# Moving GpSimd's piece of the drive table behind the recurrent unit's new state

### Which function is being tuned?

```python
def derivative(q, p, drive, coupling, bias):
    dq = q - q**3 / 3 - p + drive + tanh(q) @ coupling.T + bias
    dp = 0.08 * (q + 0.7 - 0.8 * p)
    return dq, dp
# per step: four derivatives, then q and p are advanced and clipped; q is the step's output
x = x + oscillator(cond, cond, x, coupling, bias)

def cell(h, x):                      # GRU
    gi, gh = x @ W_ih + b_ih, h @ W_hh + b_hh
    r, z = sigmoid(gi_r + gh_r), sigmoid(gi_z + gh_z)
    n = tanh(gi_n + r * gh_n)
    return (1 - z) * n + z * h
x = x + gru(cond, x)
x = x + linear_sampling(x, cond)     # weights of two neighbours, built as a matrix "hat"
x = x + block_attention_then_layernorm(x)
```

### What was edited?

The call of `late_drive(t)` moves from between `zh` and `un` to behind `hB`. The pieces themselves, their steps and all other operations stay as they are.

```diff
@@ keep(t) @@
                 nc.gpsimd.tensor_tensor(zh[:, :], zg[:, :], hB[:, :], ALU.mult).then_inc(zh_ready, 1)
-                late_drive(t)
                 if t < T:
                     pool.wait_ge(zc_ready, u + 1)
                     pool.wait_ge(n_ready, u + 1)
                     nc.gpsimd.tensor_tensor(un[:, :], zc[:, :], ng[:, :], ALU.mult).then_inc(un_ready, 1)
                     pool.wait_ge(zh_ready, u + 1)
                     pool.wait_ge(un_ready, u + 1)
                     nc.gpsimd.tensor_tensor(hB[:, :], zh[:, :], un[:, :], ALU.subtract).then_inc(hB_ready, 1)
+                    late_drive(t)
```

### What did one profiled run look like?

The page is one execution under the profiler, slowest core; times in us unless marked ns, Lnnn a source line. Parts: engine busy times, 40 slices in busy tenths (PEclk is TensorE's granted clock), DMA queues, the critical chain, the costliest instruction groups (busy, mean ns, idle before and its releaser), DMA issues.

```text
span 188.8 us, 18750 instructions
## 1 busy us (share of the span) xinstructions
PE 171.1 (91%) x8061; PEld 120.9 (64%) x8061; DVE 144.2 (76%) x783; ACT 132.0 (70%) x589; POOL 130.6 (69%) x344
## 2 busy tenths in 40 slices
PE   7496999999999999999999999999999989997900
PEld 6383777667666776667776677767666766556700
DVE  2544788888888888888888888888888885416795
ACT  5333678888778888887888788878777889434620
POOL 3523567888888888888888788887667772563392
PEclk9969999999999999999999999999999999999995
DMA  5901304230003000300110020005600000000006
GB/s 137 359 27 61 114 3 132 80 111 0 0 3 111 0 0 3 111 0 2 59 54 0 2 99 14 0 3 141 192 2 0 0 2 5 5 0 0 0 0 222
DMA packets 5080, 9.69 MB, mean 51 GB/s; under 512 B 1080, under 2 KB 3136, under 8 KB 5056
## 3 DMA queue, kind: packets, MB, share of 16 engines
q1 hardware_dynamic: 4048, 8.76, 14.3%
q10 hardware_dynamic: 1008, 0.68, 1.2%
HBM read 8.36 MB, written 1.08 MB: 50 GB/s over the span
## 4 chain that ended last, share of the span: by engine, by line
PE 66%; DVE 16%; issue 5%; ACT 4%; DMA 3%; POOL 3%; SPq 1%; DVEq 0%; POOLq 0%
PE p_x L539 21%; PE p_x L531 19%; PE p_gru L557 9%; PE p_gru L551 8%; DVE p_x L960 4%; PE p_x L652 4%; DMA wih<-in_w_ih_dram 3%; DVE q L968 2%; ACT t_full L389 2%; DVE p_x L944 2%; DVE base L947 2%; PE p_gru L546 2%; PE p_x L566 1%; DVE p_x L962 1%; PE p_gru L679 1%
## 5 line engine op out<-in xcount | busy, mean ns | idle before, releaser
L539 PEld LDWEIGHTS p_x<-t_full,coup 128*32 128x32 f32 x4096 | 47.6, 113 | 29.5 <-ACT t_full L389 27.9
L539 PE MATMUL p_x<-t_full,coup 128*32 128x32 f32 x4096 | 60.6, 199 | 2.3 <-issue 1.3
L389 ACT ACTIVATE t_full<-p_x 128x64 f32<-128x64 f32 x127 | 28.4, 223 | 28.6 <-DVE p_x L960 23.6
L531 PE MATMUL p_x<-z,onto 128*32 128x64 f32 x1024 | 43.0, 231 | 0.8 <-issue 0.4
L531 PE MATMUL p_x<-q,onto 128*32 128x64 f32 x1536 | 42.8, 221 | 0.0
L551 PE MATMUL p_gru<-wih,x 128*32 128x192 f32 x528 | 36.5, 334 | 2.8 <-DMA wih<-in_w_ih_dram 2.2
L557 PE MATMUL p_gru<-whh,hT 128*32 128x192 f32 x528 | 36.0, 333 | 0.3 <-DVE hT L1010 0.3
L531 PEld LDWEIGHTS p_x<-q,onto 128*32 128x32 f32 x1536 | 32.4, 112 | 0.0
L344 ACT ACTIVATE dist<-ixb,kon 128x256 f32<-128x256 f32 x64 | 31.9, 501 | 0.1
L960 DVE SCALAR_TENSOR_TENSOR p_x<-p_x,g 128x64 f32<-128x64 f32 x96 | 21.6, 224 | 11.1 <-PE p_x L539 6.8
L531 PEld LDWEIGHTS p_x<-z,onto 128*32 128x32 f32 x1024 | 24.4, 110 | 5.6 <-issue 1.3
(11 more groups left out here) (120 smaller groups left out, 295.3 us busy)
## 6 DMA issues: line engine op xcount, KB each, us to landing
ixb<-grid_scratch SPq DMA_DIRECT2D x8, 512.0 KB, 3.8
wih<-in_w_ih_dram SPq DMA_DIRECT2D x1, 768.0 KB, 6.6
whh<-in_w_hh_dram SPq DMA_DIRECT2D x1, 768.0 KB, 8.0
out_dram<-drv SPq DMA_DIRECT2D x4, 128.0 KB, 2.0
out_dram<-drv ACTq DMA_DIRECT2D x4, 128.0 KB, 1.8
xT<-in_x_dram SPq DMA_DIRECT2D x1, 448.0 KB, 4.1
coup<-in_coup_t_dram SPq DMA_DIRECT2D x1, 256.0 KB, 3.3
xT<-in_x_dram SPq DMA_DIRECT2D x1, 256.0 KB, 3.0
```

The costliest lines, as they stand in the source:

```text
L389: nc.scalar.activation(t_full[:, :], src, ACT.Tanh).then_inc(t_ready, 1)
L531: nc.tensor.matmul(bank[s][32 * j:32 * j + 32, :], onto[:, ONTO.index((s, k)), 32 * j:32 * j + 32], source, start=first, stop=False, skip_ ...
L539: ins = nc.tensor.matmul(bank[s][32 * j:32 * j + 32, 32 * rnn:32 * rnn + 32], coup[:, rm, P * rnn + 32 * j:P * rnn + 32 * j + 32], t_full[ ...
```

### How fast was the old version?

| what | value |
|---|---|
| median of 3 runs | 191.18 us (190.58 to 192.23) |
| profiled execution: own time | 190.57 us |
| profiled execution: span of the trace | 188.8 us |
| TensorE busy | 171.1 us, 91% |
| VectorE busy | 144.2 us, 76% |
| ScalarE busy | 132.0 us, 70% |
| GpSimd busy | 130.6 us, 69% |
| granted TensorE clock, mean | 0.977 |
| GpSimd, `late_drive` and its like (L735) | 28 operations, mean 454 ns |
| GpSimd, idle before `z1` (L745) | 14.6 us in 31 times, until VectorE's pu |

### Faster or slower?

Slower: a run takes 2.3% more time than it did.

The changed kernel takes 195.7 us, the median of 4 runs (195.44 to 195.87), against 191.26 us before (190.58 to 192.23): a ratio of 1.0228, 95% interval 1.0205 to 1.025. Its profiled execution took 195.87 us, with a span of 194.1 us. TensorE is busy for 169.3 us (171.1 before), VectorE for 145.3 (144.2), ScalarE for 132.3 (132.0) and GpSimd for 130.0 (130.6); the mean granted clock is 0.985 (0.977). The engines do the same work and wait more.

What follows compares the result with a forecast made beforehand. The loop was the chain TensorE, VectorE, ScalarE, with GpSimd close to the limit and z1 at its turn. Losses of 14 x 0.22 + 8 x 0.16 = 4.4 us, taken as 4.0 net, made 191.2 into 195.2 us, range 193.2 to 197.0.

Steps and rivals of the forecast that it cites:

- The piece ahead of `un`: GpSimd, old place: un starts 0.98 us after zh with the piece, 0.89 without, so a step gains at most 0.09 us.
- The added queue time: GpSimd between hB and the diagonal's addition: 0.28 us becomes about 0.98 with the piece, 0.70 us more.
- `z1` was said to be 0.34 us late: GpSimd's z1: 0.70 us added, less 0.27 us of slack and 0.09 us gained at un, makes it 0.34 us later.
- A part of that was said to be caught: After z1: 0.09 us before the next q is held, perhaps 0.05 more as the gate bias product runs ahead.
- The difference of 0.20 to 0.25 us: Loss left per step with piece and diagonal; taken as 14 x 0.22 us in the sum.
- the one of the eight steps with pieces of 192 elements: Steps with shorter pieces: loss 0.06 us less per step, 8 x 0.16 us.
- The two steps with a piece and no diagonal: Steps without the diagonal's addition behind the piece: a gain of some 0.1 us each.
- steps in which `z1` waits longer: A few steps with a longer wait at z1 absorb the delay; with the no-diagonal gains, 4.4 us becomes 4.0 us.
- The strongest way to the other side: Waits catch GpSimd's delay, only earlier hT remains: 24 steps gain 0.07 us each, about 189.5 us; no separate chance given.

### Why was the prediction right, and where terms were off?

The main cause of the loss: GpSimd has one queue, and behind hB that queue leads to `z1`, the sum of drive and p from which TensorE starts the next step. The piece put there lengthens it by 0.71 us (at 128 x 256), of which only 0.27 us was slack, that is, idle time in which `z1` waited for the new p. TensorE then waits for `z1` in the 22 steps that have both a piece and a diagonal, and these steps take 4.70 us instead of 4.48 (4.65 instead of 4.42 with the shorter pieces). The operation that follows the piece there is the diagonal's addition (`add_identity`, which adds 1 on the sampling matrix's diagonal). With most of it left out, which shortens that queue by 0.52 us a step, the kernel with the piece in its new place took 189.9 us instead of 195.7. On the same chip as that run the kernel before took 190.76 us, and 190.82 us with the same part of the addition left out, so the addition costs nothing where `z1` waits for p.

Point by point:

- The piece ahead of `un` was said to cost little in its old place, since `un` also waits for ScalarE's `ng`, which comes almost as late. That held: with the piece moved and most of the diagonal's addition left out, `un` starts 0.89 us after the operation ahead of it instead of 0.98, the 0.09 us of the prediction. The step gained less from it: steps without a piece take 4.42 us against 4.48 us, so 0.06 us.
- The added queue time was put at 0.70 us. Measured between starts: 0.99 - 0.28 = 0.71 us.
- `z1` was said to be 0.34 us late. In one step of the changed kernel the new p is ready at 90.52 + 0.21 = 90.73 us, and GpSimd used to start `z1` 0.08 us after that; it starts at 91.19 us, so 0.38 us late.
- A part of that was said to be caught, 0.09 us because the next q waits for `base` (VectorE's own part of it) as well as for TensorE's product, and perhaps 0.05 us on TensorE. The loss is 4.70 - 4.48 = 0.22 us a step, so 0.16 us was caught. The injection (TensorE's addition of `z1` onto PSUM) follows `z1` at 0.36 to 0.38 us now and at 0.44 us before, which is the part on TensorE, 0.06 to 0.08 us. The difference of 0.20 to 0.25 us that was predicted holds for the 14 steps with 256 elements: 14 x 0.22 = 3.1 us, and the traces show 3.26 us.
- The term that was mis-sized most is the one of the eight steps with pieces of 192 elements. The prediction took 0.06 us off there, because the piece is shorter in its new place, and had 8 x 0.16 = 1.3 us. The shorter piece had also become free in its old place: the step was 4.42 us already. So the loss is 4.65 - 4.42 = 0.23 us, no less than with the longer piece, and 1.8 us for the eight. The traces show 1.67 us; single longer steps make the rest, two before (4.67 and 4.70 us) and one after (4.93 us).
- The two steps with a piece and no diagonal were said to gain some 0.1 us each. Together they gained 0.06 us.
- Some 0.2 us more was taken off for steps in which `z1` waits longer and so absorbs the delay. The two longer steps before (4.67 and 4.70 us) did absorb it, at 4.65 us after, but another step grew from 4.43 to 4.93 us, so in sum nothing was absorbed.
- The strongest way to the other side, that GpSimd's delay would be caught entirely and only an earlier hT be left, did not come. It needs a queue with room behind hB. With that room made by leaving out most of the diagonal's addition it came in kind, but half as large: a gain of 190.76 - 189.9 = 0.9 us on the same chip, where the prediction had 24 x 0.07 = 1.7 us.

The mechanism was right. The errors in the terms are small, and most of them go one way: the loss was put too low, at 4.0 us against 4.4 us of the medians and 4.8 us of the traces. The forecast was 195.2 us, and 195.7 us was measured.

Rival explanations were tried. With the piece moved on, past the diagonal and the output addition and directly ahead of `z1`, the kernel took 195.55 us: neither a late diagonal nor other neighbours of the piece matter, only that it stands ahead of `z1`. With the piece at half its columns the kernel took 192.99 us, with steps 0.12 us shorter for a piece that is 0.11 us shorter. That the loss follows the piece's length so closely fits the loop that now sets the pace: GpSimd never waits from `un` to the next `z1`, 2.43 us, and the way from `z1` through the other engines back to `un` is the other 2.28 us of the 4.71 us step.

The step times of the two traces differ by 4.8 us in sum and the medians by 4.4 us. The four runs of the kernel before spread over 1.6 us. Beside 20 runs of it, with a median of 190.76 us, the kernel with the piece directly ahead of `z1` and the same step times of 4.70 and 4.65 us is 195.55 - 190.76 = 4.8 us slower. So the 0.4 us are likely the small number of runs; no run was made that shows it.

### What carries over to other kernels?

An engine with 69% busy time can still be one operation away from setting the pace, as GpSimd was here. Before an operation is moved in an in-order queue, look for the next operation behind the new place that another engine waits for, and compare the piece with the idle time just ahead of that operation; start-to-start distances give the price, gap included. And look at what the old place really costs: a piece that runs while its engine would wait for someone else anyway is nearly free, and steps of the same kernel that lack the piece show that without a run.

### What did the runs show of the hardware?

The piece (GpSimd's one-input operation, 128 x 256) has a duration of 0.48 us but takes 0.71 us of GpSimd's queue between two-input operations, which follow each other at 0.28 us for 128 x 64 although each has 0.32 us. The gap is on both sides of it: the piece starts 0.42 us after hB in place of 0.28, and the next operation 0.08 us after the piece's end. It is the same with the piece in three places: between `zh` and `un`, behind hB, and directly ahead of `z1`. Cutting the diagonal's addition from 256 to 16 elements a partition left 0.22 us of its 0.73 us. By these two sizes an element costs (0.73 - 0.22) / 240 = 0.002 us, an estimate, so of the 0.22 us about 0.03 us go by size and the rest is fixed.
